# The last group of a two-layer graph kernel: other banks for z, another order for u, its sums and the base rows, and single stores

## What was changed

The last group's z goes to banks 2 and 3 and no longer waits for group 14's u0. On ScalarE the last `step` copies u0 of batches 2 and 3 ahead of x1 of batches 2 and 3. On VectorE, `last_step` takes group 14's sums of squares and hidden statistics ahead of part of group 13's final ones, GpSimd does the hidden power (`hidden_rstd`) ahead of the final one, and in the tail u's rows come ahead of group 13's final bias. The last base rows stand between h_lo's chunks 1 and 2 and no longer behind the last sums. The first pair's last variance comes behind the second pair's statistics. The last two batches are stored one by one.

```diff
@@ -149,6 +149,7 @@
         LAST_BANK = (2, 3, 0, 1)
         ps_first_s = ps[:, 4, :].rearrange("p (g n) -> p g n", g=GR)
         ps_last_q = ps[:, 7, :].rearrange("p (g n) -> p g n", g=GR)
+        ps_last_zt = ps[:, 2:4, :]
         ps_end = ps[:, 4:6, :].rearrange("p a (b d) -> p (a b) d", d=D)
         ps_c2 = ps[:, 6:8, :].rearrange("p a (b d) -> p (a b) d", d=D)
 
@@ -254,9 +255,10 @@
                         load_over(g, m)
             store(Group(0, NG - 2))
             store_half(Group(0, NG - 1), HALVES[0], s["y_ready"], (NG - 1) * GR + 2)
-            store_half(Group(0, NG - 1), HALVES[1], s["y2_ready"], 2)
+            store_half(Group(0, NG - 1), (2,), s["y2_ready"], 1)
+            store_half(Group(0, NG - 1), (3,), s["y2_ready"], 2)
             sp.wait_ge(stored[0], 16 * (NG // 2))
-            sp.wait_ge(stored[1], 16 * (NG // 2 + len(HALVES) - 1))
+            sp.wait_ge(stored[1], 16 * (NG // 2 + 2))
 
         @block.tensor
         def _(pe):
@@ -346,10 +348,11 @@
                     if k % 2:
                         mm.then_inc(s["v_done"], 2)
 
-            def z_product(g):
+            def z_product(g, o=ps_zt):
 
                 pe.wait_ge(s["gp_ready"], g.n + 1)
-                wait(pe, s["u0_ready"], g.n * GR)
+                if g.n < NG - 1:
+                    wait(pe, s["u0_ready"], g.n * GR)
                 if g.n == 0:
                     pe.wait_ge(s["cbeta_ready"], 1)
                     pe.wait_ge(s["w2c_ready"], 1)
@@ -357,7 +360,7 @@
                 for k in range(GR):
                     pe.wait_ge(s["x1_ready"], g.n * GR + k + 1)
                     for c in range(DC):
-                        mm = nc.tensor.matmul(ps_zt[:, c, k * N:(k + 1) * N], x1[:, g.par, k, c * P:(c + 1) * P],
+                        mm = nc.tensor.matmul(o[:, c, k * N:(k + 1) * N], x1[:, g.par, k, c * P:(c + 1) * P],
                                               gp[:, g.par, k, :], start=True, stop=True)
                 mm.then_inc(s["z_done"], 1)
 
@@ -475,7 +478,7 @@
                     step(Group(it, k), Group(it, k + 1), Group(it - 1, k + 1))
             step(Group(0, NG - 2), Group(0, NG - 1), Group(0, NG - 3), HALVES[0])
             end = Group(0, NG - 1)
-            z_product(end)
+            z_product(end, ps_last_zt)
             pe.wait_ge(s["r1_ready"], NG * GR)
             c2_product(Group(0, NG - 2), ALL, ps_v)
             pe.wait_ge(s["h_ready"], (NG - 1) * HC)
@@ -496,10 +499,10 @@
                 act.wait_ge(s["t_done"], n.n + 1)
                 nc.scalar.copy(tt[:], ps_t).then_inc(s["tt_ready"], 1)
 
-            def zt_high(g):
+            def zt_high(g, zt=ps_zt):
                 act.wait_ge(s["z_done"], g.n + 1)
                 for c in range(DC):
-                    nc.scalar.copy(zt_hi[:, c, :], ps_zt[:, c, :]).then_inc(s["zt_hi_ready"], 1)
+                    nc.scalar.copy(zt_hi[:, c, :], zt[:, c, :]).then_inc(s["zt_hi_ready"], 1)
 
             def hidden(g, hc):
                 act.wait_ge(s["w1_done"], g.n * HC + hc + 1)
@@ -530,10 +533,10 @@
                 nc.scalar.activation(e_row[:], w_row[:], ACT.Exp, bias=w_bias[:], scale=1.0 / 16.0,
                                      accum_out=e_sum[:]).then_inc(s["e_ready"], 1)
 
-            def x1_apply(n):
+            def x1_apply(n, ks=ALL):
                 act.wait_ge(s["nmr1_ready"], n.n + 1)
                 wait(act, s["base_ready"], n.n - 1)
-                for k in range(GR):
+                for k in ks:
                     nc.scalar.activation(x1[:, n.par, k, :], r1[:, k, :], ACT.Identity, bias=nmr1[:, k:k + 1],
                                          scale=rstd1[:, k:k + 1]).then_inc(s["x1_ready"], 1)
 
@@ -575,8 +578,13 @@
                 if m:
                     xt_high(m)
                 u_copy(g, (0, 1))
-                x1_apply(n)
-                u_copy(g, (2, 3))
+                if m:
+                    x1_apply(n)
+                    u_copy(g, (2, 3))
+                else:
+                    x1_apply(n, HALVES[0])
+                    u_copy(g, (2, 3))
+                    x1_apply(n, HALVES[1])
 
             act.dma_start(wqk_raw, wqk_t).then_inc(s["wqk_loaded"], 16)
             act.dma_start(wv_raw, wv).then_inc(s["wv_loaded"], 16)
@@ -611,7 +619,7 @@
                     step(Group(it, k), Group(it, k + 1), Group(it, k + 2), Group(it - 1, k + 1), Group(it - 1, k))
             step(Group(0, NG - 2), Group(0, NG - 1), None, Group(0, NG - 3), Group(0, NG - 4))
             end = Group(0, NG - 1)
-            zt_high(end)
+            zt_high(end, ps_last_zt)
             final_norm(Group(0, NG - 3))
             for hc in range(HC):
                 hidden(end, hc)
@@ -710,10 +718,10 @@
                 V.scalar_tensor_tensor(out=nmr1[:], in0=mv1[:, :, 0], scalar=-1.0, in1=rstd1[:], op0=ALU.mult,
                                        op1=ALU.mult).then_inc(s["nmr1_ready"], 1)
 
-            def zt_low(g):
+            def zt_low(g, zt=ps_zt):
                 for c in range(DC):
                     dve.wait_ge(s["zt_hi_ready"], g.n * DC + c + 1)
-                    V.tensor_tensor(zt_lo[:, c, :], ps_zt[:, c, :], zt_hi[:, c, :].bitcast(F32),
+                    V.tensor_tensor(zt_lo[:, c, :], zt[:, c, :], zt_hi[:, c, :].bitcast(F32),
                                     ALU.subtract).then_inc(s["zt_lo_ready"], 1)
 
             def hidden_low(g, hc):
@@ -782,14 +790,19 @@
                     ins = V.bn_stats(st2[:, k, :], ps_end[:, k, :])
                 ins.then_inc(s["st2_ready"], len(ks))
 
-            def final_aggregate(g, ks=ALL):
-                part = slice(ks[0], ks[-1] + 1)
-                done = g.n * GR + ks[-1] + 1
-                dve.wait_ge(s["st2_ready"], done)
+            def final_aggregate(g):
+                final_means(g)
+                final_variances(g)
+
+            def final_means(g, ks=ALL):
+                dve.wait_ge(s["st2_ready"], g.n * GR + ks[-1] + 1)
                 for k in ks:
                     ins = V.bn_aggr(mv2[:, k, :], st2[:, k, :])
                 ins.then_inc(s["mv2_ready"], len(ks))
-                dve.wait_ge(s["mv2_ready"], done)
+
+            def final_variances(g, ks=ALL):
+                part = slice(ks[0], ks[-1] + 1)
+                dve.wait_ge(s["mv2_ready"], g.n * GR + ks[-1] + 1)
                 V.tensor_scalar(ve2[:, part], mv2[:, part, 1], EPS / 4.0, None, ALU.add).then_inc(
                     s["ve2_ready"], len(ks))
 
@@ -829,9 +842,11 @@
                 x1_aggregate(n)
                 g_scale(n)
                 x1_bias(n)
-                final_stats(last)
+                square_sums(g, ps_q)
+                final_stats(last, HALVES[0])
+                hidden_stats(g)
+                final_stats(last, HALVES[1])
                 final_aggregate(last)
-                square_sums(g, ps_q)
 
             def step(g, n, m, last, read):
                 if last:
@@ -901,29 +916,31 @@
                     step(Group(it, k), Group(it, k + 1), Group(it, k + 2), Group(it - 1, k + 1), Group(it - 2, k + 1))
             last_step(Group(0, NG - 2), Group(0, NG - 1), Group(0, NG - 3), Group(0, NG - 5))
             end = Group(0, NG - 1)
-            hidden_stats(Group(0, NG - 2))
+            u_rows(Group(0, NG - 2))
             final_bias(Group(0, NG - 3))
-            u_rows(Group(0, NG - 2))
-            zt_low(end)
+            zt_low(end, ps_last_zt)
             base_rows(Group(0, NG - 2))
             final_sum(Group(0, NG - 2), ALL, ps_v, Group(0, NG - 4))
             hidden_low(end, 0)
             hidden_low(end, 1)
+            base_rows(end)
             final_stats(Group(0, NG - 2))
             hidden_low(end, 2)
             final_aggregate(Group(0, NG - 2))
             hidden_low(end, 3)
             square_last(end)
             square_sums(end, ps_last_q)
-            base_rows(end)
             final_bias(Group(0, NG - 2))
             for ks in HALVES:
                 hidden_stats(end, ks)
             for ks in HALVES:
                 u_rows(end, ks, Group(0, NG - 2))
-            for ks in HALVES:
-                final_stats_last(end, ks)
-                final_aggregate(end, ks)
+            final_stats_last(end, HALVES[0])
+            final_means(end, HALVES[0])
+            final_stats_last(end, HALVES[1])
+            final_variances(end, HALVES[0])
+            final_means(end, HALVES[1])
+            final_variances(end, HALVES[1])
             final_bias(end, HALVES[0])
             final_norm_last(end, HALVES[1])
 
@@ -1015,6 +1032,7 @@
                 square_blocks(g)
                 x1_rstd(n)
                 if late:
+                    hidden_rstd(g)
                     final_rstd(last)
                 if m:
                     masked_adj(m)
@@ -1042,7 +1060,6 @@
                     step(Group(it, k), Group(it, k + 1), Group(it, k + 2), Group(it - 1, k + 1))
```

(1 more changed line is left out.)

## The program it belongs to

```python
# attention layer: L = softmax(w) * v, w from q, k and adj; then
x = layernorm(x + softmax(w) * (x @ Wv))
# hypergraph convolution, twice, H = (adj != 0)
conv(x, W, b) = Dn * (H @ (Be * (H.T @ (x @ W.T)))) + b
h = relu(conv(x, W1, b1))
h = layer_norm(h, gamma, beta)
y = conv(h, W2, b2)
out = layernorm(x + (y + x))
```

## The kernel as it stood

| | |
|---|---|
| measured time, median of 3 runs | 409.8 us (409.39 to 409.85) |
| time of the profiled execution | 409.26 us |
| its span | 407.5 us |
| TensorE matmul busy | 394.4 us (97%) |
| VectorE busy | 336.3 us (83%) |
| ScalarE busy | 283.5 us (70%) |
| GpSimd busy | 216.9 us (53%) |

### One profiled run, no edit

How to read it: one execution, slowest core, us unless ns; L and a number is a source line. 1 busy time by engine, 2 the same in 40 slices (tenths; PEclk the granted TensorE clock), 3 DMA queues, 4 the chain that set the end, 5 groups by cost and what they waited for, 6 DMA issues and landing times. The chain is left out here.

```text
span 407.5 us, 8053 instructions
## 1 busy us (share of the span) xinstructions
PE 394.4 (97%) x2704; PEld 357.5 (88%) x2704; DVE 336.3 (83%) x1098; ACT 283.5 (70%) x499; POOL 216.9 (53%) x200
## 2 busy tenths in 40 slices
PE   8899999999999999999999999999999999999893
PEld 7788989999898999989899998989999898999681
DVE  3576888897988889798988979798897979887875
ACT  3458576867859586785958678595868859585672
POOL 1563566565546656554665655556565555644122
PEclk9999999999999999999999999999999999999998
DMA  8821507151241615134161513415160341411102
GB/s 253 306 78 27 180 3 207 54 159 48 84 176 54 206 54 166 41 103 158 54 206 55 165 43 92 168 54 206 54 194 13 116 144 54 154 54 27 52 1 104
DMA packets 19489, 44.50 MB, mean 109 GB/s; under 512 B 4340, under 2 KB 4468, under 8 KB 19444
## 3 DMA queue, kind: packets, MB, share of 16 engines
q1 hardware_dynamic: 19160, 43.20, 32.1%
q10 hardware_dynamic: 288, 0.79, 0.6%
HBM read 35.56 MB, written 8.42 MB: 108 GB/s over the span
## 5 line engine op out<-in xcount | busy, mean ns | idle before, releaser
L266 PE MATMUL ps<-w_hi,h_lo 128*128 128x258 f32 x256 | 73.9, 289 | 0.0
L266 PE MATMUL ps<-w_hi,h_hi 128*128 128x258 f32 x256 | 73.0, 285 | 0.0
L266 PE MATMUL ps<-w_lo,h_hi 128*128 128x258 f32 x256 | 72.2, 282 | 0.0
L979 POOL TENSOR_TENSOR q<-sq 128x512 f32<-128x512 f32 x31 | 42.3, 1365 | 42.1 <-ACT sq L514 42.1
L266 PE MATMUL ps<-zt_hi,w_lo 128*128 128x512 f32 x128 | 53.6, 419 | 0.0
L507 ACT ACTIVATE h<-ps,vec_cols 128x512 f32<-128x512 f32 x64 | 43.8, 685 | 13.4 <-PE ps L266 11.8
L968 POOL TENSOR_TENSOR u_lo<-u,u_hi 128x512 fp32r<-128x512 f32 x28 | 36.2, 1291 | 29.8 <-ACT u_hi L521 25.4
L266 PE MATMUL ps<-zt_hi,w_hi 128*128 128x512 f32 x128 | 50.7, 396 | 0.0
L266 PE MATMUL ps<-zt_lo,w_hi 128*128 128x512 f32 x128 | 50.5, 395 | 0.0
L721 DVE TENSOR_TENSOR h_lo<-h,h_hi 128x512 fp32r<-128x512 f32 x64 | 44.1, 688 | 5.8 <-ACT h_hi L510 5.6
L266 PEld LDWEIGHTS ps<-w_lo,h_hi 128*128 128x128 f32 x256 | 48.8, 191 | 0.0
(11 more groups left out here) (118 smaller groups left out, 1115.5 us busy)
## 6 DMA issues: line engine op xcount, KB each, us to landing
xt_in<-in_xt SPq DMA_DIRECT2D x16, 512.0 KB, 7.5
x_in<-in_x SPq DMA_DIRECT2D x16, 512.0 KB, 6.8
out_x<-y SPq DMA_DIRECT2D x15, 512.0 KB, 2.6
at_in<-in_adj_t SPq DMA_DIRECT2D x16, 256.0 KB, 5.0
a_in<-in_adj SPq DMA_DIRECT2D x16, 256.0 KB, 5.2
mask_in<-in_nodemask SPq DMA_DIRECT2D x16, 256.0 KB, 5.9
dn_rows<-dn_dram SPq DMA_DIRECT2D x16, 256.0 KB, 4.2
f<-in_w_t SPq DMA_DIRECT2D x2, 512.0 KB, 8.9
```

Of the source, the lines that this page charges most:

```text
L266: mm = nc.tensor.matmul(o, w[a], m[b], start=first and j == 0, stop=last and j == 2)
L979: Q.tensor_tensor(q1[:, half, :], sq[:, 2 * half, :], sq[:, 2 * half + 1, :], ALU.add).then_inc(s["q1_ready"], 1)
```

## Expected

From the last group on each step waits for the one before, so almost every saving counts: 0.85 + 0.25 + 0.1 = 1.2 us off 409.8, forecast 408.6 us, in 8 cases of 10 between 408.0 and 409.4.

## Measured

Run time stayed within half a per cent, down by 0.25%.

The changed kernel took 408.53 us (median of 11 runs, 408.24 to 408.86) against 409.56 us of the kernel before on the same chip (409.06 to 409.85): 1.03 us less, ratio 0.9975 with the interval 0.9967 to 0.9983.

A forecast was written before the change was run, and what follows sets the result against it.

The forecast's parts named there:

- The start of the tail: Last group's z, rs and u: z in banks 2 and 3, earlier statistics; first W1 product about 0.85 us earlier.
- The middle: From h_lo to the last rs: q only 0.15 us earlier, TensorE waits 0.7, last rs about 396.9; 0.85 us kept.
- The end: Final statistics and stores: the first pair's variance moved back leaves 0.25 us, storing the last two batches singly perhaps 0.1.
- The other side: Base rows delay h_lo and q 1.22 us, TensorE's clock drops, products take 1 us longer: 411.0 us; slower, chance 0.05.

## Looking back

### Why the prediction was right

The whole change took the kernel from 409.56 to 408.53 us. Foretold were 408.6 us, 408.0 to 409.4, and a chance of 0.70 for a gain of over 0.2%, which the measured 0.25% (0.17 to 0.33) just meets. That the forecast is off by 0.07 us only is in part luck: it set out from 409.8 us for the kernel before, 0.24 too high, and its sum of 1.2 us was 0.17 too large; within the sum, one term was too small and two were too large.

**Main cause.** The order in which group 14's u is made. The kernel before with that order alone (the last two copies of u0 ahead of the second half of x1; sums of squares, hidden statistics and hidden power ahead of the older group's final ones) took 408.55 us against 409.28, ratio 0.9981 (0.9973 to 0.9990). Counted from the last `nmr` of x1, GpSimd's power rs of group 14 starts 0.97 us earlier, and the last rs 0.82 us earlier. Which of these moves carries it was not run apart. The moved base rows, the moved variance and the single stores together, on the kernel before, took 409.22 against 409.42, ratio 0.9994 (0.9985 to 1.0003).

**The start of the tail.** The first step was that z starts near 378.3 in its own banks, that rs of group 14 starts near 379.75, and that W1's first product comes 0.85 us earlier. z started at 378.00, rs at 379.53 instead of 380.57, W1 at 383.13 instead of 384.04. The size was right, but z's own banks, which the prediction put first, had no part in it. z in banks 2 and 3 alone took 409.33 us against 409.28, ratio 1.0014 (1.0000 to 1.0027): zt_lo waits behind u's rows on VectorE, so an early z only stands ready. With the order of u alone z ran from 378.81 to 380.83 and nothing behind it was delayed.

**The middle.** The step was that q keeps only 0.15 us of the lead, that TensorE waits 0.7 us for it, and that the path still keeps 0.85 us because the base rows no longer stand between the sums and the statistics. q kept 0.47 us (0.39 counted from the `nmr` of x1) and TensorE waited 0.41. The term that was mis-sized is the room on VectorE. The base rows, started at 388.21, let the statistics behind them start at 389.34, 1.13 us later; but from the start of these statistics to the next h_lo it is then 1.32 us instead of 1.59, and from the last h_lo to q 0.60 instead of 0.97, since idle time there is used up. So they delay q by 0.44 us, by the kernel with the base rows put back, where 0.70 (0.85 less 0.15) was foretold. The last rs started at 396.68, with 396.9 foretold, so this term was 0.99 counted from the `nmr` of x1, and not 0.85. The claim that q and the base rows hold the same point was right: with the base rows put back, q ended 0.44 us earlier and the last rs started 0.15 us later. The moved base rows are worth 0.15 to 0.19 us, and the order of u 0.82.

**The end.** The step was that the final variance's new place gives 0.25 us and the single stores 0.1. This is the step that failed. The second pair's rows did come earlier: from the last rs to their start it is 5.75 us instead of 6.24, a gain of 0.49. But the end hangs mostly on the first pair: its store is issued when ScalarE's rows are done, the first packet starts 0.83 us later, and all the bytes take 1.5 to 1.6 us from there. In the changed kernel with the pair stored at once, the second store was issued 0.38 us behind the first, in the kernel before 0.71; the end came only 0.03 us sooner for it (3.15 against 3.18 us behind the first issue). From the last rs to that first issue it is 6.40 us instead of 6.54, so only 0.14 counts. It comes from VectorE: the first pair's `nmr` stood behind the second pair's last variance at 403.05, 5.30 us from the last rs, and now waits for GpSimd's power alone, at 401.84, 5.16 us from it. The single stores cost 0.2 us instead of giving 0.1: from the first issue to the span's end it is 3.37 us in the three kernels with single stores and 3.15 to 3.19 in the five with a pair (spans unrounded), and the changed kernel with the pair stored at once took 408.21 us against 409.28, ratio 0.9970 (0.9959 to 0.9982). The likely reason is the third issue, which starts 0.85 us behind the first, while no last store landed sooner than 2.01 us after its issue. The Trainium skill, DMA: Bandwidth & Descriptors, Anatomy of one DMA, puts a fixed cost of about 2.0 us, mostly the receipt of the last write, on a transfer that GpSimd issues, and adds the bytes at 436 GB/s; for 256 KB that makes 2.6 us, an estimate from the page's figures. Here SyncE issues, and the 256 KB store of the changed kernel landed 2.0 us after its issue, the moving of its bytes included.

**The sum, measured.** Order of u 0.82, base rows 0.17, variance 0.14 up to the first issue and 0.03 behind it, single stores −0.22: 0.94 us, and the tail from the last `nmr` of x1 is 30.65 − 29.71 = 0.94 us shorter in the two profiled executions (spans unrounded). Another 0.08 us differ already at that `nmr` (376.82 against 376.74) and are no part of the change's doing that a run shows. The variance's 0.14 us is read from eight timelines, four with it (6.40 to 6.41 from last rs to first issue) and four without (6.54 to 6.56); it had no run of its own.

**The other side.** The strongest way to a slower kernel was a TensorE that pauses, loses its clock and runs the products behind it slower. In the changed kernel it pauses 0.94 us ahead of group 14's product and 0.41 ahead of q's transposes, the granted clock stays at 2.4 GHz up to the last product, and none of its 11 runs is over 408.86 us. The 411.0 us named for it are not the sum of its own terms, which give 411.2 us (409.8 plus 1.22 less 0.85, plus 1), or 410.8 with the 0.35 us of the end taken off. The danger is real, though: with z's banks changed alone, 2.21 us of idle TensorE in one piece are followed by 1.2 GHz, the product takes 3.37 us instead of 1.97, and five of 12 runs took 410.67 to 411.38 us. With z's banks and the new order of u together the pause is only 0.94 us, since u's rows come early, and none of the 37 runs of the four kernels with both took over 409.14 us.

### What to carry to other kernels

When two chains meet (here z with its low part, and u with its product), speed up the one that comes last and look for whose row the other one stands behind: an early z was worth nothing, an early u nearly everything, and an early z alone left TensorE with one long pause in place of two short ones, behind which the clock fell in the traced run. Work that is moved off the end of a path into an engine's idle time is worth the difference between two arrivals (0.15 to 0.19 us of the 1.22 us here), not its length. At the end of a kernel look at when the first of the last stores is issued and how long the bytes take; a later row that gets faster counts only if the transfer engines are not still full with the earlier ones, and cutting the last store finer cost 0.2 us.

### What the runs showed of the hardware that was not expected

About 2 us of TensorE idle time did not cost the same in one kernel as in another. Pauses of 1.49 and 0.50 us, with a z product of 2.02 us between them, left the clock at 2.4 GHz in the profiled execution and no run of that kernel near 411 us; one pause of 2.21 us brought 1.2 GHz in the profiled execution, and 12 runs came in two lots about 2.0 us apart (medians 409.19 and 411.17). Whether it is the one piece or the 0.22 us more in all that counts was not run apart, and seven of the 12 runs did not lose the time.

Storing two batches of 128 KB each instead of one pair of 256 KB raised the packets of the last transfers from 288 to 432 for the same 0.52 MB.

No last store of the eight kernels, of 128 or of 256 KB, landed sooner than 2.01 us after its issue by SyncE, and the first packet of the first one started 0.83 us behind its issue. An issue took 0.33 us, or 0.43 to 0.45 where it followed the one before at once.
